# Mixture of experts: each choice sorted by itself and padded to 128, its rows fetched and added in the expert stage

## The chip, the core and the metric

One core of a Trainium2 chip runs the whole program. The metric is device time in microseconds (us); smaller is better. The five engines are named as in the profile: PE is TensorE's matrix unit and PEld its weight loads, DVE is VectorE, ACT is ScalarE, POOL is GpSimd, SP issues most plain transfers. A name with a q behind it (DVEq) is what that engine's sequencer does itself, such as loading a register.

## The reference

The input is 128 sequences of 64 tokens with 128 features, 8192 tokens. Four residual layers follow each other, each on a layer-normalized input: a spectral graph layer, a mixture of 8 experts of which each token takes its two best, a second graph layer that ends in small LSTMs, and a mixture in which each token takes one. The change is in the first mixture:

```python
gate_logits = xf @ Wg + bg
top_w, top_i = jax.lax.top_k(gate_logits, 2)
top_w = jax.nn.softmax(top_w, axis=-1)
w_dense = jnp.sum(jax.nn.one_hot(top_i, E) * top_w[..., None], axis=1)
for e in range(E):                      # E = 8, xf is 8192 x 128
    h = gelu(xf @ W1[e] + b1[e])        # 128 -> 512
    out = out + w_dense[:, e:e+1] * (h @ W2[e] + b2[e])   # 512 -> 128
```

## The kernel before

Tokens lie in `k.X`, 128 to a tile, 64 token tiles. The program is a row of blocks, each with one instruction stream per engine and a barrier behind it. The first mixture has three of them and reaches into a fourth.

**`gate0`** makes the normalized rows, stores them in device memory as `z`, and leaves masks of the first and the second choice (`k.K1`, `k.K2`) and the weights `k.W1`, `k.W2`.

**`route`** sorts. It is called with both choices together and a block of 256 (`SLOT_TILE`), so each expert's list, first and second choices mixed, is padded to a multiple of 256: 71 tiles of 256 slots at most. VectorE works out, in a chain of small steps, the slot of every token and choice (`k.seat`) and the expert of every tile (`k.expert`). Then a loop of 128 steps (64 token tiles, two choices) turns slots into a list of tokens: VectorE makes a mask of 142 columns (`ohh`, line 1211), ScalarE one of 128 (`above`, line 1230), and TensorE multiplies the two (line 1244) into one accumulator; four of each are in flight. The result is `k.sitter`, the token in each slot. `route` is called once more near the end of the program, for the last mixture: one choice, 64 steps, masks of 72 columns.

**`experts`** runs the tiles. Per tile t: GpSimd copies two columns of indices (line 1276) and starts two indirect transfers, each of 128 rows of `z` (line 1280); TensorE transposes them (line 1350); ScalarE copies the result out (line 1324); TensorE multiplies by the expert's up weights, four matmuls of 256 columns (line 1365); ScalarE applies gelu, four times 128x256 (line 1336); TensorE multiplies by the down weights (line 1380); VectorE adds a bias (line 1314), and SP stores 256 rows to `y`. TensorE's order is up(t), transpose(t+1), down(t-1). VectorE reads the expert's number into a register (lines 1289 and 1307), copies that expert's up bias and up weights for the next tile into one of two buffers (lines 1292, 1293), and does the sum of the tile before. Since a tile has one expert, there is one register load for each of the two uses.

**`gnn1`**, the second graph layer, starts by putting the mixture's result together. For each token tile GpSimd fetches two times 128 rows of `y`, first and second choices (line 1566), eight token tiles ahead; VectorE adds each, scaled, to `k.X` (lines 1578 and 1580), takes statistics (line 1585), and for every group of four token tiles works out mean and inverse deviation (lines 1591 to 1601). ScalarE normalizes (line 1650), and the layer's matmuls and gates follow, all on 16 groups.

The last stage, `experts_out`, already sorts by blocks of 128 with tiles of two halves, each with its own expert: VectorE there loads two registers per tile (line 1454) and adds per half (lines 1459, 1463). The LSTM loops stand between (lines 1742 to 1848).

## Time and profile before

| | |
|---|---|
| median of 3 runs | 1664.29 us (1664.20 to 1666.21) |
| the profiled execution | 1664.03 us |
| its span, first to last instruction | 1662.3 us |
| mean granted TensorE clock | 0.874 |
| POOL, indirect transfers of `experts` (line 1280) | 142, 975 ns each |
| POOL, indirect transfers of `gnn1` (line 1566) | 128, 1017 ns each |
| DVE, first sort's masks (line 1211) | 128, 37.6 us busy |
| ACT, gelu of `experts` (line 1336) | 284, 471 ns each |

The profile describes one execution. Its page gives each engine's busy time, the clock that TensorE was granted (1.00 is 2.4 GHz, 0.50 is 1.2 GHz) and groups of instructions by line. The trace behind it can be asked for the instructions of a stretch in order of time, for one line's instructions with the shortest, median and longest duration, and for each engine's busy time in chosen stretches. A bracket behind a row is the time for which the engine sat idle before it, and what ended the wait; "issue" means that it waited for nothing but its own sequencer. The program's blocks follow each other, so a stretch of the timeline is a stage: the first sort runs from 444 to 511 us, the expert tiles from 511 to 794, the second graph layer from 794 to 1013.

### The profile page before, as it was taken

How to read it: one execution, taken by the hardware profiler on the slowest of the kernel's cores; microseconds unless marked ns; L12 is line 12 of the kernel's file. 1: busy time of each engine (PE TensorE's matmuls, PEld its weight loads, DVE VectorE, ACT ScalarE, POOL GpSimd, SP SyncE). 2: the span in 40 equal slices, each digit the busy share in tenths (PEclk: the TensorE clock that was granted, in tenths of full speed). 3: DMA queues.
4: the chain of work that ended last, by engine and by line, in shares of the span. 5: the costliest groups of instructions: out<-in, count | busy, mean ns of one | idle time of the engine just before them, and what ended most of it. 6: DMA issues, size and time to landing. Idle time of an engine off the chain costs nothing. (4 is left out here: it accounts for less than half of the span.)

```text
span 1662.3 us, 26868 instructions
## 1 busy us (share of the span) xinstructions
PE 1245.0 (75%) x5977; PEld 885.0 (53%) x5978; DVE 839.0 (50%) x3407; ACT 767.4 (46%) x1922; POOL 599.0 (36%) x1015
## 2 busy tenths in 40 slices
PE   2444325397577999999478788999998797677776
PEld 1233314276466999998244443445444354656665
DVE  5777899856683222222567663444445533611111
ACT  3555534221175555544154444655556454533332
POOL 4666345100004655554677720000000000057775
PEclk9999855686588999999687978999998798589999
DMA  9300000001101222222111100000000232222221
GB/s 264 84 1 2 1 0 1 1 1 59 42 0 34 70 70 72 71 67 60 52 50 48 46 16 0 0 0 0 0 0 0 59 91 53 1 61 76 76 74 44
DMA packets 85697, 68.45 MB, mean 41 GB/s; under 512 B 18630, under 2 KB 74511, under 8 KB 85628
## 3 DMA queue, kind: packets, MB, share of 16 engines
q1 hardware_dynamic: 71228, 36.32, 8.6%
q0 software_dynamic: 14400, 31.39, 7.2%
q8 instruction: 21, 0.34, 0.1%
q14 instruction: 48, 0.39, 0.1%
HBM read 41.55 MB, written 26.64 MB: 41 GB/s over the span
## 5 line engine op out<-in xcount | busy, mean ns | idle before, releaser
L1431 POOL DMA_INDIRECT g_Z<-z,sitter x72 | 70.6, 980 | 519.9 <-SPq L1417 491.9
L1336 ACT ACTIVATE c_H<-ps,c_b 128x256 f32<-128x256 f32 x284 | 117.4, 471 | 131.5 <-PE ps L1365 130.7
L1280 POOL DMA_INDIRECT c_Z<-z,c_idx x142 | 138.4, 975 | 81.0 <-POOLq L1278 57.5
L1778 PE MATMUL ps<-BIG,w_ihT 128*128 x364 | 156.5, 579 | 5.4 <-ACTq L1791 5.4
L1566 POOL DMA_INDIRECT d_Y<-y,seat x128 | 130.2, 1017 | 60.3 <-issue 36.9
L1380 PE MATMUL ps<-w_dn,c_H 128*128 x1136 | 139.3, 276 | 1.5 <-ACT c_H L1336 1.5
L1365 PE MATMUL ps<-c_ZT,c_w 128*128 128x256 f32 x568 | 136.3, 383 | 1.2 <-ACT c_ZT L1324 1.2
L1380 PEld LDWEIGHTS ps<-w_dn,c_H 128*128 128x128 f32 x1136 | 132.4, 192 | 3.6 <-issue 3.4
L1778 PEld LDWEIGHTS ps<-BIG,w_ihT 128*128 128x128 f32 x364 | 69.9, 192 | 86.9 <-issue 86.9
L1483 ACT ACTIVATE g_H<-ps,bias_cols 128x256 f32<-128x256 f32 x144 | 60.4, 471 | 111.8 <-PE ps L1520 111.0
L1365 PEld LDWEIGHTS ps<-c_ZT,c_w 128*128 128x128 f32 x568 | 103.6, 192 | 13.4 <-ACT c_ZT L1324 2.1
L1786 PE MATMUL ps<-e_hs,w_hhT 128*128 128x512 f32 (+1 forms) x256 | 110.0, 572 | 0.0
L1314 DVE TENSOR_TENSOR c_ys<-ps,b_dn 128x256 f32<-128x256 f32 x71 | 30.2, 425 | 155.8 <-PE ps L1380 155.8
L1276 POOL COPY c_idx<-sitter 128x1 int32 (+1 forms) x142 | 21.6, 179 | 237.9 <-POOLq L1127 212.7
L1508 PE MATMUL ps<-w_dn,g_H 128*128 x576 | 74.2, 283 | 36.7 <-ACT g_H L1483 31.0
L1459 DVE TENSOR_TENSOR g_ys<-ps,b_dn 128x128 f32<-128x128 f32 x72 | 17.6, 286 | 157.9 <-PE ps L1508 157.9
L376 PE MATMUL ps<-h_M,h_xsc 64*128 64x63 f32 (+61 forms) x124 | 37.5, 392 | 76.7 <-POOL h_xsc L221 74.6
L1508 PEld LDWEIGHTS ps<-w_dn,g_H 128*128 128x128 f32 x576 | 68.0, 194 | 43.9 <-issue 43.9
L1438 POOL DMA_INDIRECT out_dram<-g_ys,K x72 | 72.5, 1007 | 25.7 <-issue 20.7
L376 PEld LDWEIGHTS ps<-h_M,h_xsc 64*128 64x128 f32 x124 | 30.9, 309 | 93.2 <-DVE h_M L536 85.3
L1786 PEld LDWEIGHTS ps<-e_hs,w_hhT 128*128 128x128 f32 x256 | 48.6, 190 | 56.1 <-issue 53.2
L1520 PE MATMUL ps<-g_ZT,w_up 128*128 128x256 f32 x288 | 70.2, 388 | 1.5 <-ACT g_ZT L1472 1.5
(497 smaller groups left out, 2763.7 us busy)
## 6 DMA issues: line engine op xcount, KB each, us to landing
y<-c_ys SPq DMA_DIRECT2D x71, 128.0 KB, 1.8
z<-ZB SPq DMA_DIRECT2D x32, 256.0 KB, 2.5
z<-X SPq DMA_DIRECT2D x16, 256.0 KB, 3.9
c_Z<-z,c_idx POOLq DMA_INDIRECT x142, 2.5
w_up<-in_L_ffn_W_dram SPq DMA_DIRECT2D x1, 2048.0 KB
w_dn<-in_L_ffn_W_dram SPq DMA_DIRECT2D x8, 256.0 KB
w_dn<-in_L_ffn_Wd_dram SPq DMA_DIRECT2D x8, 256.0 KB
d_Y<-y,seat POOLq DMA_INDIRECT x128, 2.5
```

The source lines that it names most:

```text
L376: pe.matmul(ps[1][:, r], xsc.to_broadcast([N, P]), M[:, r], start=True, stop=True).then_inc(s_xm, 1)
L1280: pool.indirect_dma_start(Z[u][:, h, :], None, z, bass.IndirectOffsetOnAxis(ap=idx[h][u][:, 0:1], axis=0)).then_inc(fetched[u], 16)
L1336: act.activation(H[u][:, c, :], UP[u][c // 2][:, c % 2 * SLOT_TILE:(c % 2 + 1) * SLOT_TILE], ACT.Gelu, bias=(b1[u] if w_up is not None els ...
L1365: pe.matmul(UP[u][c // 2][:, c % 2 * SLOT_TILE:(c % 2 + 1) * SLOT_TILE], (w1[u] if w_up is not None else w_up_all)[:, c * P:(c + 1) * P], ...
L1380: last = pe.matmul(Y[v][:, h * D:(h + 1) * D], H[v][:, c, h * P:(h + 1) * P], w2[:, ds(es[h % kinds] * (C * D) + c * D, D)], start=(c == 0 ...
L1431: pool.indirect_dma_start(Z[t % DEPTH][h][:, :], None, z, bass.IndirectOffsetOnAxis(ap=k.sitter[:, t * HALVES + h:t * HALVES + h + 1], axis=0)
L1438: pool.indirect_dma_start(out, bass.IndirectOffsetOnAxis(ap=k.place[:, t * HALVES + h:t * HALVES + h + 1], axis=0), ys[t % DEPTH][h][:, :] ...
L1508: last = pe.matmul(Y[u][:, h * D:(h + 1) * D], H[u][:, c, h * P:(h + 1) * P], w2[:, ds(es[h] * (C * D) + c * D, D)], start=(c == 0), stop= ...
L1520: pe.matmul(UP[u][c // 2][:, c % 2 * SLOT_TILE:(c % 2 + 1) * SLOT_TILE], k.w_up1[:, c * P:(c + 1) * P], ZT[u][:, :], start=True, stop=True ...
L1566: pool.indirect_dma_start(Y[b][f][:, :], None, y, bass.IndirectOffsetOnAxis(ap=k.seat[f][:, n:n + 1], axis=0)).then_inc(fetched[b], 16)
L1778: last = pe.matmul(view(k.ps[4 * u + j], wide, lanes), k.w_ihT[:, w, :], state(i, u, s, p, wide, lanes), start=True, stop=(s == 0))
L1786: pe.matmul(view(k.ps[4 * u + j], wide, lanes), k.w_hhT[:, w, :], view(hs[u], wide, lanes), start=False, stop=True).then_inc(fed, 1)
```

## The change

The first sort becomes a function of its own, `route_choices`. Each choice is sorted by itself, in a region of 72 blocks (`REGION`) of 128 slots; the second choice's region begins behind the first one's. Every half tile of 128 slots now has its own expert, and there are 72 tiles of 256 slots. The chain of small steps works on both choices at once, with bf16 masks for the two counting matmuls; the experts of the tiles are worked out behind the loop. In the loop, of 128 steps as before, a mask has the 72 columns of its choice's region and not 142.

`experts_in` takes the place of `experts`. Up weights and biases are copied per half, two of each per tile, and the up product is eight matmuls of 128 columns; gelu runs per half, eight times 128x128. GpSimd's stream is written out without the index copies. In tiles 0 to 35 (first choices) it starts three indirect transfers per tile: two for a tile to come, and one, into `k.BIG`, of the second half of a tile 36 later. In tiles 36 to 71 (second choices) only one transfer fetches `z` rows, and VectorE copies the other half out of `k.BIG` (`stage`). From tile 41 GpSimd fetches per tile the finished first-choice rows of two token tiles, and from tile 40 VectorE adds them to `k.X` (`combine`). `gnn1` fetches and adds second choices alone.

```diff
+REGION = -(-((B * N + E * (P - 1)) // P) // 2) * 2
+SLOTS0 = 2 * REGION * P
+def route_choices(nc, k, sem):
+            for c in range(n):
+                dve.tensor_copy(M[:, c, :, :], by_expert(choices[c])).then_inc(marks, 1)
...
+                    ts_(ohh[b][:, :], k.irow[:, c * REGION:(c + 1) * REGION], hi[:, ds(t + c * TILES, 1)], k.token[:, ds(t, 1)],
+                        ALU.is_equal, ALU.mult).then_inc(oh_ready, 1)
...
+def experts_in(nc, k, sem, z, y):
-                for h in range(HALVES):
-                    pool.tensor_copy(idx[h][u][:, :], k.sitter[:, ds(t * HALVES + h, 1)]).then_inc(copied, 1)
+            for t in range(2, NT):
+                pool.wait_ge(turned, t - 1)
+                fetch(t, 0)
+                if t < SECOND:
+                    fetch(t, 1)
+                    fetch_ahead(SECOND + t)
...
+                if t > COMBINE:
+                    for m in range(2):
+                        fetch_result(2 * (t - COMBINE - 1) + m)
...
+            def weights(t, u, freed, busy):
+                es = experts_of(dve, t)
...
+                for h in range(HALVES):
+                    last = dve.tensor_copy(w1[u][h][:, :], up_w[:, ds(es[h] * HID, HID)])
...
+                for h in range(HALVES):
+                    last = dve.tensor_copy(b1[u][h][:, :], k.b_up0[:, ds(es[h] * C, C)])
...
+            def stage(t, u):
+                dve.wait_ge(turned, t - 1)
+                dve.tensor_copy(Z[u][1][:, :], k.BIG[:, ds((t - SECOND) * P, P)]).then_inc(staged, 1)
+            def combine(m, b, r):
+                dve.wait_ge(y_in[b], r * 16)
+                dve.scalar_tensor_tensor(out=x_rows[:, ds(m * D, D)], in0=rows[b][:, :], scalar=k.W1[:, ds(m, 1)],
+                                         in1=x_rows[:, ds(m * D, D)], op0=ALU.mult, op1=ALU.add).then_inc(used, 1)
+            def biased(t, u, r):
+                es = experts_of(dve, t)
+                dve.wait_ge(dn, t + 1)
...
-                for f in range(2):
-                    pool.indirect_dma_start(Y[b][f][:, :], None, y,
+                pool.indirect_dma_start(Y[b][:, :], None, y,
...
-                link(stt(out=k.X[:, n, :], in0=Y[b][0][:, :], scalar=k.W1[:, n:n + 1], in1=k.X[:, n, :],
-                         op0=ALU.mult, op1=ALU.add))
```

On VectorE the loop over expert tiles reads before as follows, one tile of it (ISA is a sequencer's step on registers, TENSOR_LOAD a register load).

```order
L1289 ISA
L1289 TENSOR_LOAD expert
L1289 ISA x2
L1292 ISA
L1292 COPY c_b<-bias_cols 128x4
L1293 ISA
L1293 COPY c_w<-w_up 128x512
L1307 REGISTER_ALU
L1307 TENSOR_LOAD expert
L1307 ISA x2
L1314 ISA
L1314 TENSOR_TENSOR c_ys<-ps,b_dn 128x256
```

In the changed kernel a tile among the second choices begins on VectorE with two loads and then reads:

```order
L1483 ISA
L1483 COPY c_w_0_0<-w_up 128x512
L1483 ISA
L1483 COPY c_w_0_1<-w_up 128x512
L1488 ISA
L1488 COPY c_b_0_0<-bias_cols 128x4
L1488 ISA
L1488 COPY c_b_0_1<-bias_cols 128x4
L1493 ISA
L1493 COPY c_Z_1<-BIG 128x128
L1497 ISA
L1497 SCALAR_TENSOR_TENSOR X<-c_rows,W,X 128x128
```

After a second such add it ends, on the same engine, with two more loads and two sums, of which the first is shown:

```order
L1419 TENSOR_LOAD expert
L1419 ISA x3
L1419 TENSOR_LOAD expert
L1419 ISA x2
L1504 REGISTER_ALU
L1506 ISA
L1506 TENSOR_TENSOR c_ys<-ps,b_dn 128x128
```

So on VectorE two register loads and three operations per tile became four loads and nine operations.

On GpSimd a tile, in its loop, was two index copies and two transfers:

```order
L1276 ISA
L1276 COPY c_idx_1<-sitter 128x1
L1276 ISA
L1276 COPY c_idx_1<-sitter 128x1
L1280 DMA c_Z<-z,c_idx_1 128x128 x2
```

It now reads, at a first-choice tile:

```order
L1424 DMA c_Z_0<-z,sitter 128x128
L1424 DMA c_Z_1<-z,sitter 128x128
L1430 DMA BIG<-z,sitter 128x128
L1424 DMA c_Z_0<-z,sitter 128x128
L1424 DMA c_Z_1<-z,sitter 128x128
```

The third transfer is the half fetched ahead, and the index copies are gone. Late in the second choices a tile is one transfer of `z` and two of `y`.

## Rows read from the trace of the kernel before

**Rows 1.** The page, part 1: busy us (share of the span) xinstructions, each engine.

```profile
PE 1245.0 (75%) x5977; PEld 885.0 (53%) x5978; DVE 839.0 (50%) x3407; ACT 767.4 (46%) x1922; POOL 599.0 (36%) x1015
```

**Rows 2.** Busy time by stretch: window, us, each engine, granted clock, DMA share, GB/s.

```profile
444.00:465.00 21.00, 4.26 (x6) 1.85 (x6) 15.73 (x35) 0.20 (x1) 0.00 (x0) 0.50 0.00 0
465.00:510.00 45.00, 41.87 (x258) 36.50 (x258) 37.71 (x129) 41.49 (x128) 0.00 (x0) 0.93 0.00 0
...
527.00:787.00 260.00, 258.45 (x1783) 238.66 (x1782) 67.69 (x205) 131.96 (x343) 150.43 (x266) 1.00 0.27 68
...
835.00:989.00 154.00, 120.74 (x415) 64.80 (x416) 109.96 (x441) 69.26 (x136) 99.02 (x95) 0.84 0.16 41
```

**Rows 3.** Timeline, sort ahead of its loop: start, us, engine, line, [idle before <-releaser].

```profile
463.14 0.73 DVE L1200 TENSOR_REDUCE r_ef<-r_te 1x71 f32<-1x568 f32 x1
```

**Rows 4.** Timeline, first sort's loop, ScalarE.

```profile
466.40 42.54 ACT L1230 ACTIVATE r_above<-irow,r_before_lo 128x128 f32<-128x128 f32 x124 [0.32 <-PE ps L1244]
```

**Rows 5.** Timeline, second sort's loop, ScalarE.

```profile
1428.80 26.98 ACT L1230 ACTIVATE t_above<-irow,t_before_lo 128x128 f32<-128x128 f32 x64 [19.09 <-DVEq L1206]
```

**Rows 6.** Line 1244, the loops' matmuls: duration ns min/median/max.

```profile
L1244 PE MATMUL ps<-r_ohh,r_above x256: 282/284/605, 465.4 to 509.3; 128*128 128x142 f32 x128
...
L1244 PE MATMUL ps<-t_ohh,t_above x128: 421/421/489, 1429.4 to 1456.5; 128*128 128x72 f32 x128
```

**Rows 7.** Busy time by stretch, inside the two loops; columns as in rows 2.

```profile
480.00:508.00 28.00, 26.08 (x173) 22.24 (x171) 24.38 (x86) 26.94 (x86) 0.00 (x0) 1.00 0.00 0
1433.00:1456.00 23.00, 23.00 (x110) 23.00 (x110) 15.75 (x54) 21.42 (x54) 0.00 (x0) 0.50 0.00 0
```

**Rows 8.** Timeline, one tile of the mixture before; columns as in rows 3.

```profile
602.50 1.89 PE L1365 MATMUL ps<-c_ZT,c_w 128*128 128x256 f32 x8
602.91 0.42 DVE L1314 TENSOR_TENSOR c_ys<-ps,b_dn 128x256 f32<-128x256 f32 x1 [2.00 <-PE ps L1380]
...
603.56 1.70 ACT L1336 ACTIVATE c_H<-ps,c_b 128x256 f32<-128x256 f32 x4 [1.76 <-PE ps L1365]
603.78 0.17 DVE L1292 COPY c_b<-bias_cols 128x4 f32 x1 [0.45 <-issue]
603.90 0.43 DVE L1293 COPY c_w<-w_up 128x512 f32 x1
...
604.44 1.95 PE L1380 MATMUL ps<-w_dn,c_H 128*128 x16
...
605.16 0.38 ACT L1324 ACTIVATE c_ZT<-ps 128x256 f32<-128x256 f32 x1
...
606.23 1.03 PE L1365 MATMUL ps<-c_ZT,c_w 128*128 128x256 f32 x4
```

**Rows 9.** Line 1454, VectorE's two register loads for one tile of the last stage.

```profile
L1454 DVEq TENSOR_LOAD <-expert x2: 298/300/303, 1474.7 to 1475.3; - x2
```

**Rows 10.** Timeline, last stage, VectorE on 128-column tiles.

```profile
1474.15 0.49 DVE L1459 TENSOR_TENSOR g_ys<-ps,b_dn 128x128 f32<-128x128 f32 x2 [14.93 <-PE ps L1508]
1474.55 0.60 DVE L1463 SCALAR_TENSOR_TENSOR g_ys<-g_ys,g_Z 128x128 f32<-128x128 f32 x2
```

**Rows 11.** Timeline, second graph layer, GpSimd's gathers.

```profile
797.66 0.94 POOL L1566 DMA_INDIRECT d_Y<-y,seat  x1 [0.30 <-issue]
...
798.91 0.94 POOL L1566 DMA_INDIRECT d_Y<-y,seat  x1 [0.30 <-issue]
```

**Rows 12.** Timeline, second graph layer, VectorE's work on one token tile.

```profile
910.57 0.35 DVE L1580 SCALAR_TENSOR_TENSOR X<-d_Y,W,X 128x128 f32<-128x128 f32 x1
...
910.96 0.29 DVE L1585 BATCH_NORM_STATS2 st<-X 128x6 f32<-128x128 f32 x1
911.17 0.33 DVE L1578 SCALAR_TENSOR_TENSOR X<-d_Y,W,X 128x128 f32<-128x128 f32 x1
```

**Rows 13.** Line 1601, last step of a group's statistics, and who waited for it.

```profile
L1601 DVE SCALAR_TENSOR_TENSOR mean<-gm,rstd x13: 161/161/164, 843.1 to 988.8; 128x4 f32<-128x4 f32 x13
...
  ACT ZB L1650: 45.2, 13
```

More of the change, by code:

```diff
@@ L55 @@
 DEPTH, BEHIND = 4, 4
+Y_RING = 8
 ORDER = (1, 0, 2, 3)
@@ L203, in _ @@
             pool.wait_ge(s_const, CONSTS - 1)
-            pool.affine_select(out=k.upper[:, :], in_=k.upper[:, :], compare_op=ALU.is_ge, fill=1.0, base=0,
+            pool.affine_select(out=k.upper[:, :], in_=k.upper[:, :], compare_op=ALU.is_ge, fill=0.0, base=0,
                                pattern=[[-1, P]], channel_multiplier=1).then_inc(s_const, 1)
@@ new lines, in paired @@
+def paired(eng, step, first, stop):
+    with eng.Fori(0, (stop - first) // 2) as i:
+        for j in range(2):
+            step(i * 2 + (first + j), j, i + first // 2, first)
+def experts_in(nc, k, sem, z, y):
+    staged, w_ready, b_ready, turned, turned_sb, up, gelu, dn, y_ready, used = (
+        sem("c_" + n) for n in "staged w b turned turned_sb up gelu dn y used".split())
+    HALVES = SLOT_TILE // P
+    z_in = [[sem(f"c_z{u}{h}") for h in range(HALVES)] for u in range(2)]
+    ahead = [sem(f"c_ahead{n}") for n in range(2)]
+    y_in = [sem(f"c_y{b}") for b in range(Y_RING)]
+    stored = [sem(f"c_stored{u}") for u in range(2)]
@@ L1385, in _ @@
+            for m in range(2 * (NT - COMBINE - 1), TILES):
+                fetch_result(m)
         @block.sync
@@ new lines, in _, with turn_out, step @@
+        @block.scalar
+        def _(act):
+            def turn_out(t, u):
+                act.wait_ge(turned, t + 1)
+                act.activation(ZT[u][:, :], TR[u][:, 0:SLOT_TILE], ACT.Copy).then_inc(turned_sb, 1)
+            def step(t, u, r, first):
+                act.wait_ge(b_ready, t + 1)
+                if not (isinstance(t, int) and t < 2):
+                    act.wait_ge(dn, t - 1)
+                for c in range(C):
+                    if c % 2 == 0:
+                        act.wait_ge(up, t * PER + (c + 2) * HALVES)
+                    for h in range(HALVES):
+                        o = c % 2 * SLOT_TILE + h * P
+                        act.activation(H[u][:, c, h * P:(h + 1) * P], UP[u][c // 2][:, o:o + P], ACT.Gelu,
+                                       bias=b1[u][h][:, c:c + 1]).then_inc(gelu, 1)
+                if not (isinstance(t, int) and t == NT - 1):
+                    turn_out(t + 1, 1 - u)
+            turn_out(0, 0)
+            for t in range(2):
+                step(t, t, 0, 0)
+            paired(act, step, 2, NT - 2)
+            for t in range(NT - 2, NT):
+                step(t, t % 2, t // 2, 0)
@@ new lines, in _, with turn, down, step @@
+        @block.tensor
+        def _(pe):
+            w2 = k.w_dn0[:, :, :, :].rearrange("p e c d -> p (e c d)")
+            def turn(t, u, r, first):
+                pe.wait_ge(z_in[u][0], r * 16 + 16)
+                if first < SECOND:
+                    pe.wait_ge(z_in[u][1], r * 16 + 16)
+                else:
+                    pe.wait_ge(staged, t - (SECOND - 1))
+                if not (isinstance(t, int) and t < 2):
+                    pe.wait_ge(turned_sb, t - 1)
+                for h in range(HALVES):
+                    last = pe.transpose(TR[u][:, h * P:(h + 1) * P], Z[u][h][:, :], k.ident[:, :])
+                last.then_inc(turned, 1)
+            def down(t, u):
+                es = experts_of(pe, t)
+                pe.wait_ge(gelu, t * PER + PER)
+                if not (isinstance(t, int) and t < 2):
+                    pe.wait_ge(y_ready, t - 1)
+                for h in range(HALVES):
+                    for c in range(C):
+                        last = pe.matmul(Y[u][:, h * D:(h + 1) * D], H[u][:, c, h * P:(h + 1) * P],
+                                         w2[:, ds(es[h] * (C * D) + c * D, D)], start=(c == 0), stop=(c == C - 1))
+                last.then_inc(dn, 1)
+            def step(t, u, r, first):
+                known = isinstance(t, int)
+                if not known or t < NT:
+                    pe.wait_ge(turned_sb, t + 1)
+                    pe.wait_ge(w_ready, t + 1)
+                    if not known or t >= 2:
+                        pe.wait_ge(gelu, (t - 1) * PER)
+                    for c in range(C):
+                        for h in range(HALVES):
+                            o = c % 2 * SLOT_TILE + h * P
+                            pe.matmul(UP[u][c // 2][:, o:o + P], w1[u][h][:, c * P:(c + 1) * P], ZT[u][:, h * P:(h + 1) * P],
+                                      start=True, stop=True).then_inc(up, 1)
+                if not known or t < NT - 1:
+                    turn(t + 1, 1 - u, r + u, first)
+                if not known or t >= 1:
+                    down(t - 1, 1 - u)
+            def one(t):
+                step(t, t % 2, t // 2, t + 1)
+            turn(0, 0, 0, 0)
+            for t in range(4):
+                one(t)
+            paired(pe, step, 4, SECOND - 2)
+            for t in range(SECOND - 2, SECOND):
+                one(t)
+            paired(pe, step, SECOND, NT - 2)
+            for t in range(NT - 2, NT + 1):
+                one(t)
```

341 lines of the change are left out of this document (212 added, 129 removed).

## The prediction

> **What bounds the kernel now.** The page's first part [rows 1] names no single bound: TensorE is busy 75% of the span and the others half of it or less. The program is a row of stages with barriers, so I read busy time stage by stage, since a microsecond counts only where the stage's own limit moves. The reader should see three limits. In the expert tiles TensorE is busy 258.45 of 260 us at full clock [rows 2]: it is the bound, and the timeline of one tile shows nothing else near it. One tile's up product starts at 602.50 and the next one's at 606.23 [rows 8], 3.73 us per tile; 71 tiles take 265 us of the 283 between 511 and 794, and the rest is start and tail. In the sort's loop no engine is full (TensorE 41.87, ScalarE 41.49, VectorE 37.71 of 45 us [rows 2]): three engines hand four buffers round, and a step takes 42.54/124 = 0.343 us [rows 4]. In the second graph layer GpSimd looks like the bound, since 128 gathers at 1.25 us start to start [rows 11] are 160 us. It is not: the 13 groups from 843.1 to 988.8 come every 145.7/12 = 12.1 us [rows 13], where eight gathers take 10.0. The period belongs to a chain through VectorE's adding and statistics and ScalarE, which waits 45.2 us in these 13 groups for the last step of the statistics [rows 13].
>
> **The sort.** Ahead of the loop VectorE is busy 15.73 of 21 us [rows 2], so this part costs what VectorE's list costs. The experts of the tiles move behind the loop; the reduction among them is 0.73 us [rows 3] and the four steps some 1.9. Copying and subtracting totals fall away (1.4), both choices' small steps are shared, and a second scan and a wider fill come in (about 2). I take 3.5 us off ahead of the loop and put 1 back behind it, where the expert list still waits for a one-lane reduction: **-2.5**, between -4 and +2.
>
> The loop keeps its 128 steps; only the mask goes from 142 columns to 72. The trace has such a loop, the second sort's, with the same three instructions. It is not faster but slower: 26.98/64 = 0.42 us a step [rows 5], its matmuls 421 ns against 284 [rows 6]. The reason stands in the windows [rows 7]: the first loop runs at clock 1.00 while TensorE is busy 26.08 of 28 us, the second stays at 0.50, that is 1.2 GHz, though TensorE is busy 23.00 of 23. Both begin at the slow level; the wide one rises, the narrow one never does. The changed loop is the narrow one twice over, so I cost it by that row: 128 x (0.42 - 0.343) = **+10**. If the clock rises all the same it is -2 (ScalarE's and VectorE's share stays), which is the other bound.
>
> The Trainium skill, TensorE: Matmul & The Clock Gate, Part 1, speaks against this term: the slow state is the default and activity releases it, so a TensorE busy without a break should be let up. By that rule the sum would be 12 us less. The row of the second sort disagrees, since there TensorE shows no idle time and the clock stays at 0.50; I go by the row, and keep the rule's result as a rival.
>
> **Start of the tiles.** The two index copies ahead of the first gather go, **-1**.
>
> **The expert tiles.** TensorE first: sixteen passes of 128 columns take 1.95 us and eight of 256 columns 1.89 [rows 8], so splitting the up product by halves adds 0.06 a tile, 3.79. ScalarE: the first gelu starts 1.06 after the up product; eight of 128 columns cost between 1.7 us (time by columns) [rows 8] and 2.7 (as the 128-column masks, 0.343 each) [rows 4], and the copy out 0.38. That ends 3.1 to 4.2 after the start; I take 3.7, just covered. If that cover is gone the tile grows to 4.2. GpSimd: three transfers at 1.25 are 3.75, covered too.
>
> VectorE is the one that was idle, and it is where I see the new bound. Its list per tile, start to start, in a second-choice tile: from a sum to the first copy was 0.87 with one register load (602.91 to 603.78) [rows 8], and a second load adds 0.6 (starts 1474.7 and 1475.3) [rows 9], so 1.47. Two weight copies, 0.43 long each, about 0.38 apart, 0.76. Two bias copies at 0.12 [rows 8], 0.25. The copy out of the big buffer has no row: a quarter of the columns of the weight copy, between 0.17 and 0.3, I take 0.2. Two scaled adds, 0.26 apart (two in 0.60) [rows 10], 0.52. Then two loads again before the sums can start, 1.35, and the second sum 0.2 behind the first (two in 0.49) [rows 10]. That is 4.75; a load runs beside the operation just handed over, for which I take off 0.25: **4.5 us**. Without the staged copy and the adds it is 4.03, less 0.15: **3.9 us**, already above TensorE's 3.79. VectorE is in order, so behind a late load stand the weights that TensorE waits for. The sum: 40 tiles x 3.9 + 32 x 4.5 = 300 us against 265, **+35**. Bounds: if nothing overlaps, 4.1 and 4.9, +56; if the loads are hidden altogether, TensorE sets 72 x 3.79 = 273, +8. I stand nearer to the middle since rows 8 show a load exposed even when VectorE has time (0.45 us idle, put down to issue).
>
> **The second graph layer.** GpSimd halves its gathers, but that is off the chain except at the start: the first group needs four gathers and not eight, 4 x 1.25 = 5, and the next two groups are no longer held at 10.0; 7 together. In each later group four linked adds go: one token tile now takes 0.39 from an add to the statistics and 0.21 from there to the next (910.57, 910.96, 911.17) [rows 12], 0.60, and the removed add was 0.37 more; four are 1.5 us per group. What is late next is TensorE: the stretch runs at clock 0.84 [rows 2], so in some groups its matmuls are slow and would become the limit. I count 1.0 per group for 13 groups, 13, so **-20**, between -12 and -27.
>
> **Sum.** -2.5 + 10 - 1 + 35 - 20 = +21.5 us. On the profiled execution's span that is 1662.3 to 1683.8; its own time, 1664.03, is 0.26 under the median of the runs, 1664.29, and 1.7 lie outside the span. So the median becomes 1664.3 + 21.5 = **1686 us**.
>
> **The rivals.**
> *The sort's clock rises* (the rule above). For it: the first sort's loop did rise to the full clock. Against it: the same narrow loop in this trace did not in 27 us. 12 us less: 1674.
> *VectorE keeps pace.* Place: every expert tile; mechanism: its register loads run beside its copies and adds instead of after them. It decides once VectorE's round in the second choices is under TensorE's 3.79. For it: its busy time in the tiles before is 67.69 of 260 us [rows 2], and by durations alone the new list is 2.7 us (2 x 0.43 + 2 x 0.17 + 0.2 + 2 x 0.35 + 2 x 0.29). Against: the exposed load of rows 8. The tiles then cost +8, and the sum is -2.5 + 10 - 1 + 8 - 20 = -5.5: 1659, faster than before. With the sort's clock risen as well it is 1647.
> *The tile chains add up.* TensorE waits for the staged half in mid tile and then still has its own two register loads ahead of the down product, so VectorE's and TensorE's delays follow each other: tiles by the upper bound, +56, 1707.
> That the change does not do what it says would show as unchanged gather counts; the order of instructions excludes it.
>
> **How the numbers follow.** Forecast 0.50, sort's clock alone 0.15, VectorE keeps pace 0.22, both 0.05, chains add up 0.08. A measurement of this kernel can tell about 0.2%, 3.3 us, from no change. Faster: both (0.05) and most of the case at 1659 (0.15), 0.20. Same: the rest of that case and a little of the forecast's lower edge, 0.09. Slower: 0.71. The range leaves out the two far cases: 1654 to 1702. It takes in half and more of the case at 1659 and, above, a forecast with 4.7 us per late tile and only 12 us won in the graph layer.
>
> **What the profile after would show.** Right: the sort's loop at clock 0.50 and 54 us; expert tiles 3.9 us apart before tile 36 and 4.4 to 4.6 behind tile 40, with TensorE idle ahead of the up product and the wait put down to VectorE's copies; VectorE's idle time there put down to issue; graph-layer groups 10.6 to 12 us apart. Wrong: tiles at 3.8 us with TensorE over 97% busy to the end (then VectorE kept pace), a loop of 42 us, or groups of the graph layer under 10 us, which would mean that gathers had been in its chain after all.

## The result and the profile after

| | before | after |
|---|---|---|
| median | 1664.25 us (6 runs, 1660.95 to 1666.21) | 1682.35 us (6 runs, 1680.24 to 1685.54) |
| ratio, 95% interval | | 1.0111 [1.0096, 1.0127] |
| the profiled execution's span | 1662.3 us | 1679.3 us |
| mean granted TensorE clock | 0.874 | 0.871 |

The changed kernel is 1.1% slower. The difference of the spans, 17.0 us, is explained below by stages. The landmarks are the first and last starts that the trace gives for single lines. Before the change (ScalarE's masks in the first sort, gathers of the tiles, gathers of the graph layer, last step of each group's statistics, the LSTM's first products):

```profile
L1230 ACT ACTIVATE r_above<-irow,r_before_lo x128: 384/387/403, 464.8 to 508.6; 128x128 f32<-128x128 f32 x128
...
L1280 POOL DMA_INDIRECT c_Z<-z,c_idx x142: 940/964/1398, 512.8 to 776.9; - x142
...
L1566 POOL DMA_INDIRECT d_Y<-y,seat x128: 938/944/1712, 793.9 to 967.4; - x128
...
L1601 DVE SCALAR_TENSOR_TENSOR mean<-gm,rstd x16: 161/161/164, 809.5 to 988.8; 128x4 f32<-128x4 f32 x16
...
L1778 PE MATMUL ps<-BIG,w_ihT x364: 539/592/1217, 1013.6 to 1265.8; 128*128 x182
```

The same five after it:

```profile
L1364 ACT ACTIVATE r_above<-irow,r_before_lo x128: 385/401/402, 459.9 to 513.8; 128x128 f32<-128x128 f32 x128
...
L1424 POOL DMA_INDIRECT c_Z<-z,sitter x108: 938/944/1246, 519.4 to 816.6; - x108
...
L1793 POOL DMA_INDIRECT d_Y<-y,seats x64: 938/942/1051, 835.9 to 984.5; - x64
...
L1826 DVE SCALAR_TENSOR_TENSOR mean<-gm,rstd x16: 161/161/165, 846.1 to 1008.8; 128x4 f32<-128x4 f32 x16
...
L2003 PE MATMUL ps<-BIG,w_ihT x364: 539/592/1215, 1031.1 to 1282.9; 128*128 x182
```

| stretch | before | after | difference | forecast |
|---|---|---|---|---|
| up to the first mask of the sort's loop | 464.8 | 459.9 | -4.9 | -3.5 |
| loop, first to last mask | 43.8 | 53.9 | +10.1 | +10 |
| from there to the first gather of the tiles | 4.2 | 5.6 | +1.4 | 0 |
| tiles, to the first gather of the layer | 281.1 | 316.5 | +35.4 | +35 |
| graph layer, to the LSTM's first product | 219.7 | 195.2 | -24.5 | -20 |
| from there to the end | 648.7 | 648.2 | -0.5 | 0 |
| sum | | | +17.0 | +21.5 |

Busy time by stretch, after (columns as in rows 2): the sort's loop, tiles of the first choices, tiles of the second choices, the graph layer.

```profile
461.00:515.00 54.00, 54.00 (x255) 54.00 (x254) 40.38 (x127) 49.88 (x125) 0.00 (x0) 0.50 0.00 0
...
535.00:668.00 133.00, 130.53 (x1122) 125.98 (x1121) 47.39 (x199) 80.89 (x297) 95.12 (x98) 1.00 0.35 82
...
680.00:816.00 136.00, 128.32 (x1035) 117.95 (x1034) 61.68 (x268) 74.26 (x273) 88.88 (x90) 1.00 0.26 72
...
862.00:1005.00 143.00, 115.14 (x443) 64.09 (x442) 92.88 (x379) 74.04 (x144) 42.86 (x46) 0.90 0.08 22
```

In the loop TensorE is busy all of the time at half clock, where rows 2 had clock 0.93. In the late tiles TensorE has come down to 94% (128.32 of 136 us, after 130.53 of 133 in the early ones), and VectorE with 61.68 of 136 looks far from full. What holds these tiles is only seen in the timeline. Late tiles after the change (columns as in rows 3):

```profile
724.15 0.49 DVE L1506 TENSOR_TENSOR c_ys<-ps,b_dn 128x128 f32<-128x128 f32 x2 [0.91 <-issue]
...
726.59 0.76 DVE L1483 COPY c_w<-w_up 128x512 f32 x2 [1.95 <-issue]
...
727.62 2.05 PE L1605 MATMUL ps<-c_ZT,c_w 128*128 128x128 f32 x16 [0.68 <-DVE c_w L1483]
...
729.45 0.49 DVE L1506 TENSOR_TENSOR c_ys<-ps,b_dn 128x128 f32<-128x128 f32 x2 [1.29 <-issue]
...
732.26 2.05 PE L1605 MATMUL ps<-c_ZT,c_w 128*128 128x128 f32 x16 [0.35 <-DVE c_w L1483]
...
733.88 0.49 DVE L1506 TENSOR_TENSOR c_ys<-ps,b_dn 128x128 f32<-128x128 f32 x2 [1.07 <-issue]
...
738.22 0.49 DVE L1506 TENSOR_TENSOR c_ys<-ps,b_dn 128x128 f32<-128x128 f32 x2 [0.92 <-issue]
```

VectorE's pauses are put down to issue, each of them where two registers are loaded, and TensorE stands idle until the weights are copied (0.68 and 0.35). From sum to sum it is 4.43 us (729.45 to 733.88) and 4.34 (to 738.22), the next is 4.29, but 5.30 in the tile before them. The longer one is where VectorE's loop of four tiles turns: it branches at 724.4, between a sum and the next loads, and again at 742.7, four tiles on. The loads themselves, by line (the row counts two, first and last start):

```profile
L1419 DVEq TENSOR_LOAD <-expert x2: 300/308/315, 729.7 to 730.4; - x2
```

A load's record is 0.31 us long, but the next one starts 0.6 to 0.7 later.

The spacing of tiles comes from VectorE's sums, of which a tile has two records. Since the tiles between two turns of the loop differ, each window holds sixteen intervals, that is four turns. "Early" are tiles 10 to 26, of first choices, and "late" tiles 46 to 62, where everything early runs. After the change:

```profile
L1506 DVE TENSOR_TENSOR c_ys<-ps,b_dn x34: 280/286/292, 575.3 to 639.7; 128x128 f32<-128x128 f32 x34
...
L1506 DVE TENSOR_TENSOR c_ys<-ps,b_dn x34: 280/287/293, 724.2 to 797.7; 128x128 f32<-128x128 f32 x34
```

The last record is the second half of its tile and starts 0.2 later than the first half, so the early tiles are (64.4 - 0.2)/16 = 4.01 us apart and the late ones (73.5 - 0.2)/16 = 4.58. The forecast had 3.9 and 4.5. The spacings of the changed kernel and its variants below are worked out in this way; where a window has another count, it is given.

### The profile page after: what moved, and what is told of

Its sections match the earlier page's. It is cut to its first block and busy times, and to the rows that moved or that the text cites. A ratio compares the mean times of both kernels' runs of the same rounds, so it can differ in the third digit from the quotient of the medians.

```text
span 1679.3 us, 29694 instructions
## 1 busy us (share of the span) xinstructions
PE 1270.0 (76%) x6578; PEld 928.4 (55%) x6580; DVE 878.5 (52%) x3661; ACT 815.8 (49%) x2215; POOL 573.7 (34%) x875
## 5 line engine op out<-in xcount | busy, mean ns | idle before, releaser
L1557 ACT ACTIVATE c_H<-ps,c_b 128x128 f32<-128x128 f32 x576 | 156.7, 383 | 125.3 <-PE ps L1605 125.3
L1424 POOL DMA_INDIRECT c_Z<-z,sitter x108 | 105.1, 973 | 289.8 <-POOLq L1263 220.7
L1605 PE MATMUL ps<-c_ZT,c_w 128*128 128x128 f32 x1152 | 145.7, 280 | 10.0 <-DVE c_w L1483 6.6
L1591 PE MATMUL ps<-w_dn,c_H 128*128 x1152 | 145.8, 280 | 2.6 <-ACT c_H L1557 1.5
L1605 PEld LDWEIGHTS ps<-c_ZT,c_w 128*128 128x128 f32 x1152 | 135.8, 194 | 16.3 <-issue 13.0
L1483 DVE COPY c_w<-w_up 128x512 f32 x144 | 57.6, 442 | 104.9 <-PE ps L1605 56.6
L1793 POOL DMA_INDIRECT d_Y<-y,seats x64 | 60.4, 944 | 102.3 <-DVE X L1805 81.1
L1506 DVE TENSOR_TENSOR c_ys<-ps,b_dn 128x128 f32<-128x128 f32 x144 | 35.2, 286 | 83.9 <-PE ps L1591 55.6
```

Of the source, the lines that this page charges most:

```text
L1424: pool.indirect_dma_start(Z[t % 2][h][:, :], None, z, bass.IndirectOffsetOnAxis(ap=k.sitter[:, t * HALVES + h:t * HALVES + h + 1], axis=0) ...
L1557: act.activation(H[u][:, c, h * P:(h + 1) * P], UP[u][c // 2][:, o:o + P], ACT.Gelu, bias=b1[u][h][:, c:c + 1]).then_inc(gelu, 1)
L1591: last = pe.matmul(Y[u][:, h * D:(h + 1) * D], H[u][:, c, h * P:(h + 1) * P], w2[:, ds(es[h] * (C * D) + c * D, D)], start=(c == 0), stop= ...
L1605: pe.matmul(UP[u][c // 2][:, o:o + P], w1[u][h][:, c * P:(c + 1) * P], ZT[u][:, h * P:(h + 1) * P], start=True, stop=True).then_inc(up, 1)
```

## The experiments

The theory after the result: late tiles are held by VectorE's in-order list of register loads, the sort's loop by TensorE's clock, which stays low while its products are narrow, and the layer gains by itself. The main rival for the tiles was TensorE's own list: it too loads two registers per tile now, ahead of the down product. Kernels without an interval were run once; they are compared by their traces.

**The sort's mask widened.**

```diff
-        ohh = [mine(f"ohh{b}", [P, REGION]) for b in range(DEEP)]
+        ohh = [mine(f"ohh{b}", [P, n * REGION]) for b in range(DEEP)]
-                    ts_(ohh[b][:, :], k.irow[:, c * REGION:(c + 1) * REGION], hi[:, ds(t + c * TILES, 1)], k.token[:, ds(t, 1)],
+                    ts_(ohh[b][:, :], k.irow[:, 0:n * REGION], hi[:, ds(t + c * TILES, 1)], k.token[:, ds(t, 1)],
-                    pe.matmul(LIST[:, c * REGION:(c + 1) * REGION], above[b][:, :], ohh[b][:, :],
+                    pe.matmul(LIST[:, 0:n * REGION], above[b][:, :], ohh[b][:, :],
```

> The changed kernel with masks of 144 columns in the sort's loop in place of 72, everything else as it is. Theory (TensorE keeps the slow clock in this loop because its products are narrow): the clock rises to 1.00 inside the loop as it did before the change, a step takes 0.34 us in place of 0.427, the loop 44 us in place of 54, and the kernel is 10 us faster than the changed one, near 1672. Rival (the loop is slow for another reason, such as two choices side by side or two regions of one accumulator): the clock stays at 0.50, 144 columns then cost more than 72, a step 0.5 us or more, and the kernel is 10 us or more slower than the changed one, 1692 or above. Tiles and graph layer as in the changed kernel.

Measured: 1671.46 us, ratio to before 1.0051 [1.0034, 1.0068]. Line 1381's products in the changed kernel:

```profile
L1381 PE MATMUL ps<-r_ohh,r_above x256: 421/421/489, 460.5 to 514.9; 128*128 128x72 f32 x128
```

and with the wide mask, with a window inside its loop:

```profile
L1381 PE MATMUL ps<-r_ohh,r_above x256: 286/286/608, 460.3 to 503.4; 128*128 128x144 f32 x128
...
475.00:500.00 25.00, 23.38 (x153) 19.84 (x152) 21.77 (x77) 24.09 (x77) 0.00 (x0) 1.00 0.00 0
```

Twice the columns take 43.1 us in place of 54.4, at clock 1.00. The two choices still alternate, so that part of the rival falls. A product now covers the whole accumulator and not one of its two regions, so this run alone does not clear the regions; the second sort does. It has one choice and one region, has the slow clock with 72 columns as well [rows 7], and loses it when widened (see "The second sort widened as well"). The narrow product with its slow clock is the cause. Why this TensorE, busy without a break, is not given the full clock stays open: the edit changed the width and with it everything that the width changes, and no run separates those.

**Registers kept on VectorE.** The sum takes the expert's number from the register that the weight copy loaded two steps earlier:

```diff
+            held = [[dve.alloc_register(f"held{j}{h}") for h in range(HALVES)] for j in range(4)]
+            def kept(j):
+                return [dve.snap(held[j][h], min_val=0, max_val=E - 1) for h in range(HALVES)]
-            def weights(t, u, freed, busy):
-                es = experts_of(dve, t)
+            def weights(t, u, freed, busy, j):
+                for h in range(HALVES):
+                    dve.reg_load(held[j][h], k.expert[0:1, ds(t * HALVES + h, 1)])
+                es = kept(j)
...
-            def biased(t, u, r):
-                es = experts_of(dve, t)
+            def biased(t, u, r, j):
+                es = kept(j)
```

> The changed kernel, with VectorE keeping an expert's number in a register from the weight copy to the sum two steps later: two register loads per tile and not four. Theory (VectorE's register loads are the bound of the late tiles): VectorE's round falls by 2 x 0.65 = 1.3 us, so tiles of the second choices come 3.9 to 4.0 us apart in place of 4.55, 32 x 0.6 = 19 us less; tiles of the first choices gain 0 to 0.2 each, 0 to 8 us. In all 1655 to 1664. Rival 1 (TensorE's own two register loads ahead of the down product are the bound): no more than 5 us less, 1677 or above. Rival 2 (the data operations of VectorE and the staged half are the bound): the same, since no data operation goes.

Measured: 1662.56 us, ratio 1.0001 [0.9991, 1.0011]; late and early tiles:

```profile
L1513 DVE TENSOR_TENSOR c_ys<-ps,b_dn x34: 279/286/293, 717.7 to 780.3; 128x128 f32<-128x128 f32 x34
...
L1513 DVE TENSOR_TENSOR c_ys<-ps,b_dn x34: 278/286/293, 574.9 to 638.5; 128x128 f32<-128x128 f32 x34
...
L1485 DVEq TENSOR_LOAD <-expert x2: 299/316/332, 721.7 to 722.1; - x2
```

Late tiles fall from 4.58 to 3.90, with every data operation in place: the theory holds, the rivals fall. The last row shows that the edit did a second thing. Loaded in this form two loads start some 0.4 us apart and not 0.6 to 0.7, and no test of the value's range follows them; so VectorE's list lost more than the two loads, and how much each part gave isn't separated. By the price of a load that an added one shows below (0.65 us), the two loads alone would do: 4.58 - 1.30 = 3.28 is an estimate well under 3.90. Early tiles stay at 3.96, so something else holds them once VectorE's loads are gone.

**One load on TensorE.**

```diff
-                es = experts_of(pe, t)
+                es = [pe.value_load(k.expert[0:1, ds(t * HALVES, 1)], min_val=0, max_val=E - 1)] * HALVES
```

> The changed kernel with one register load on TensorE per tile and not two: both halves are multiplied by the down weights of the first half's expert, so the second half's expert is left out there. Theory (VectorE's loads are the bound of the late tiles, TensorE's only a small part of the early ones): the second choices' tiles stay at 4.5 us, those of the first choices fall from 4.0 to 3.85, 40 x 0.15 = 6 us less, 1676. Rival 1 (TensorE's loads are the bound in both): both kinds fall to 3.8, 16 to 30 us less.

Measured: 1678.29 us, span 1676.5, 2.8 less than the changed kernel's. Late tiles 4.57, early ones 4.02: nothing gained in either by itself, against the 0.15 a tile that was expected in the early ones. So in the changed kernel as it is TensorE's second load holds neither kind of tile. Some 1.5 of the 2.8 us come in the tiles between the two kinds.

**Both together.**

> The two edits before together: kept registers on VectorE, one load on TensorE (the second half's expert left out of the down product). Theory: the two costs lie on different engines and both go, tiles 3.80 apart throughout, as TensorE's own work allows; the tile stage takes 282 to 287 us in place of 316.5, the kernel 1648 to 1653. If the tiles stay at 3.95 or more, a third cost (eight small gelus and the copy out behind them) holds them.

Measured: 1653.37 us, span 1651.7. Early tiles, then late ones:

```profile
L1513 DVE TENSOR_TENSOR c_ys<-ps,b_dn x34: 279/286/293, 573.4 to 634.2; 128x128 f32<-128x128 f32 x34
...
L1513 DVE TENSOR_TENSOR c_ys<-ps,b_dn x34: 278/286/292, 712.2 to 773.1; 128x128 f32<-128x128 f32 x34
```

Both kinds are 3.79 apart, what TensorE's own passes need; between 575 and 635 us it is busy all of the time (columns as in rows 2):

```profile
575.00:635.00 60.00, 60.00 (x541) 60.00 (x540) 24.85 (x96) 38.55 (x143) 45.37 (x49) 1.00 0.32 86
```

So the early tiles have two limits of nearly the same length. VectorE's list holds them at 4.01; with its loads gone TensorE's second load holds them at 3.96, and only with both gone do they fall to 3.79. The tile stage takes 288.4 us (519.7 to 808.1), 1.4 above what was expected; two tiles where the first choices end take 4.48 and 5.33.

**One load more, on VectorE** (added to the changed kernel):

```diff
             def weights(t, u, freed, busy):
+                dve.value_load(k.expert[0:1, ds(t * HALVES, 1)], min_val=0, max_val=E - 1)
                 es = experts_of(dve, t)
```

> The changed kernel with one more register load per tile on VectorE, ahead of the weight copy. Theory (in the tiles of the second choices VectorE's list of loads is the bound, and a load costs 0.65 to 0.7 us of it): those tiles go from 4.53 to 5.2, 32 x 0.7 = 22 us. In the tiles of the first choices, where taking two loads away changed little, VectorE's list is close behind the limit: it becomes the limit, 4.02 to 4.3 or more, 10 to 25 us. In all 1714 to 1730. Rival (VectorE is not the bound, the kept registers helped through something else): under 1690.

Measured: 1724.33 us. Early, then late:

```profile
L1507 DVE TENSOR_TENSOR c_ys<-ps,b_dn x34: 280/286/293, 580.8 to 656.0; 128x128 f32<-128x128 f32 x34
...
L1507 DVE TENSOR_TENSOR c_ys<-ps,b_dn x34: 280/292/292, 751.8 to 835.7; 128x128 f32<-128x128 f32 x34
```

Early 4.69 (from 4.01), late 5.23 (from 4.58): a load whose record is 0.3 us long costs 0.68 and 0.65 a tile, 42 us in all. That is the distance at which one load follows another, so in both kinds of tile VectorE's list is the limit, and the early ones are no exception.

**One load more, on TensorE** (added to the kernel before):

```diff
+                    if w_up is not None:
+                        pe.value_load(k.expert[0:1, ds(t - 1, 1)], min_val=0, max_val=E - 1)
                     es = [pe.value_load(k.expert[0:1, ds(t * kinds + (h - kinds), 1)], min_val=0, max_val=E - 1)
```

> The kernel before with one more register load per tile on TensorE ahead of the down product, so that it loads two as the changed kernel does. It prices TensorE's second load where nothing else limits. Theory, from the two runs with one load taken away: 0.10 to 0.13 us a tile, 71 x 0.12 = 8 us, tiles 3.85 apart, 1671 to 1673. If it costs its whole length of 0.7 us, tiles at 4.4 and 1710; if it is hidden, no change.

Measured: 1669.09 us beside 1664.39. Between 545 and 665 us, with the added load and in the kernel before:

```profile
L1314 DVE TENSOR_TENSOR c_ys<-ps,b_dn x31: 424/425/426, 546.3 to 662.6; 128x256 f32<-128x256 f32 x31
```

```profile
L1314 DVE TENSOR_TENSOR c_ys<-ps,b_dn x32: 424/425/426, 546.4 to 662.9; 128x256 f32<-128x256 f32 x32
```

116.3/30 = 3.88 against 116.5/31 = 3.76: the same load costs TensorE 0.12 us a tile on the mean. The cost is not spread over the tiles. In this window seven of eight come at the old distances, 3.84 and 3.63 in turn, and the eighth takes about a microsecond more, such as the tile whose sum stands 4.78 behind the one before it. TensorE and its weight loads stand idle ahead of the down product there:

```profile
614.90 2.05 PE L1382 MATMUL ps<-w_dn,c_H 128*128 x16 [0.89 <-ACT c_H L1336]
617.09 0.42 DVE L1314 TENSOR_TENSOR c_ys<-ps,b_dn 128x256 f32<-128x256 f32 x1 [3.36 <-PE ps L1382]
```

The kernel before shows a faint form of it at the same tiles (3.88 in place of 3.63); why it is every eighth stays open. That the other seven pay nothing fits the trace of the changed kernel. TensorE's sequencer loads its two registers at 728.1 and 728.9, while the up product that it handed over before runs from 727.62 to 729.67:

```profile
L1419 PEldq TENSOR_LOAD <-expert x2: 297/302/308, 728.1 to 728.9; - x2
```

The tile stage grew by 6.7 us (512.8 to 800.6).

**The split alone.** In the changed kernel nothing is fetched or added early:

```diff
-            for t in range(SECOND, SECOND + 2):
-                fetch_ahead(t)
...
                 fetch(t, 0)
-                if t < SECOND:
-                    fetch(t, 1)
-                    fetch_ahead(SECOND + t)
-                if t == COMBINE + 1:
...
+                fetch(t, 1)
...
-                step(s, s % 4, s // 4, s >= SECOND - 2, COMBINE <= s < NT)
+                step(s, s % 4, s // 4, False, False)
```

and `gnn1` as before the change.

> The changed kernel without anything early: tiles of the second choices fetch both halves themselves, and the graph layer fetches and adds both choices as before the change (7 token tiles ahead and not 8, for space). What is left of the change is the sort and the tiles of two experts. Theory: all tiles come 3.95 to 4.02 apart as those of the first choices do now, 72 x 4.0 = 288 and 18 for start and tail, 306 us in place of 281 before; the graph layer as before, 220; the sort 6.5 us longer. In all 1664 + 25 + 6.5 = 1695, 13 us slower than the changed kernel, so the early adds earn more (24.5 in the layer) than they cost (32 x 0.5 = 16 in the tiles), but little. Rival (the sum of early work costs more than it earns): under 1682.

Measured: 1687.01 us, span 1685.3. All tiles are 4.00 apart, the early ones too, though they start no third gather here; so the third gather does not hold them. The stage takes 298.9 us, 7 less than expected, because I had taken too much for start and tail. The landmarks:

```profile
L1424 POOL DMA_INDIRECT c_Z<-z,sitter x144: 938/944/1246, 519.3 to 800.8; - x144
...
L1780 POOL DMA_INDIRECT d_Y<-y,seats x128: 940/944/1709, 818.2 to 998.0; - x128
...
L1992 PE MATMUL ps<-BIG,w_ihT x364: 538/592/1215, 1037.3 to 1289.3; 128*128 x182
```

So the +35.4 of the tile stage are 17.8 for the split (298.9 - 281.1) and 17.6 for the early work (316.5 - 298.9). The layer without early adds takes 219.1, with them 195.2. The early work earns 23.9 and costs 17.6; the sort and the split cost the rest.

**The layer's change alone**, in the kernel before:

```diff
-                for f in range(2):
-                    pool.indirect_dma_start(Y[b][f][:, :], None, y,
-                                            bass.IndirectOffsetOnAxis(ap=k.seat[f][:, n:n + 1], axis=0)
+                pool.indirect_dma_start(Y[b][:, :], None, y,
+                                        bass.IndirectOffsetOnAxis(ap=k.seat[1][:, n:n + 1], axis=0)
...
-                link(stt(out=k.X[:, n, :], in0=Y[b][0][:, :], scalar=k.W1[:, n:n + 1], in1=k.X[:, n, :],
-                         op0=ALU.mult, op1=ALU.add))
```

> The kernel before with the changed graph layer: it fetches and adds second choices alone, and the first choices' results are left out of the sum. It measures the layer's gain by itself. Theory (the layer's gain is four fewer linked adds per group and a shorter start, and does not depend on the tiles): 22 to 25 us less, 1640 to 1643. Rival (part of the gain comes from the changed order of rows or the state that the tile stage leaves): 15 us or less.

Measured: 1638.63 us, 25 less than the kernel before beside it (1663.68). Its layer, from 793.0 to 988.2:

```profile
L1565 POOL DMA_INDIRECT d_Y<-y,seat x64: 938/943/1051, 793.0 to 941.0; - x64
...
L1775 PE MATMUL ps<-BIG,w_ihT x364: 539/592/1217, 988.2 to 1240.4; 128*128 x182
```

That is 195.2 us, to a tenth what the changed kernel's layer takes. The gain is the layer's own. The run takes away gathers and adds together and so cannot tell which of them gives it.

**Wide mask and kept registers.** Both edits above.

> The changed kernel with both edits that each worked alone, masks of 144 columns in the sort's loop and VectorE's kept registers. They lie in different stages, so by theory they add up: span 1679.3 - 10.5 - 18.1 = 1650.7, time 1652.5, 0.6% faster than the kernel before. If they share something, more than 1656.

Measured: 1651.09 us, ratio 0.9931 [0.9917, 0.9945]. They add up.

**And the experts in pairs.** One small step behind the sort's loop packs the two experts of a tile, and each engine loads one number and takes it apart:

```diff
+            both = k.expert[:, :].rearrange("p (t h) -> p t h", h=2)
+            link(stt(out=k.pair[:, :], in0=both[:, :, 1], scalar=float(E), in1=both[:, :, 0], op0=ALU.mult, op1=ALU.add))
...
-            return [eng.value_load(k.expert[0:1, ds(t * HALVES + h, 1)], min_val=0, max_val=E - 1) for h in range(HALVES)]
+            return split(eng, eng.value_load(k.pair[0:1, ds(t, 1)], min_val=0, max_val=E * E - 1))
+        def split(eng, v):
+            return [eng.snap(v & (E - 1), min_val=0, max_val=E - 1), eng.snap((v >> 3) & (E - 1), min_val=0, max_val=E - 1)]
```

> As the wide mask with kept registers, and the experts of a tile's two halves packed into one number by one more small step behind the sort's loop, so that TensorE and VectorE each load one register per tile and take it apart with register arithmetic. Theory (the load itself is the price; arithmetic is small): TensorE's share as in the run with one load, 9.5 us less than with kept registers alone, less what the arithmetic and the added step take, 1 to 3: 1643 to 1648. Rival (register arithmetic costs as much as a load): 1652 to 1656, no gain.

Measured: 1642.93 us, ratio 0.9876 [0.9861, 0.9891]. Late tiles (91.1 - 0.2)/24 = 3.79 apart:

```profile
L1517 DVE TENSOR_TENSOR c_ys<-ps,b_dn x50: 291/292/293, 691.4 to 782.5; 128x128 f32<-128x128 f32 x50
```

That is the same 3.79 as with the loads left out, so taking the number apart costs nothing that shows; the load was the price. The theory had 1643 to 1648.

**The second sort widened as well**, masks, accumulator and zeros of 144 columns (`wide` is 144):

```diff
-        ohh = [mine(f"ohh{b}", [P, cols_]) for b in range(DEEP)]
+        ohh = [mine(f"ohh{b}", [P, wide]) for b in range(DEEP)]
-                    dve.tensor_scalar(ohh[b][:, :], k.irow[:, 0:cols_], hi[c][:, ds(t, 1)], k.token[:, ds(t, 1)],
+                    dve.tensor_scalar(ohh[b][:, :], k.irow[:, 0:wide], hi[c][:, ds(t, 1)], k.token[:, ds(t, 1)],
-                    pe.matmul(LIST[:, 0:cols_], above[b][:, :], ohh[b][:, :], start=False, stop=False).then_inc(oh_used, 1)
+                    pe.matmul(LIST[:, 0:wide], above[b][:, :], ohh[b][:, :], start=False, stop=False).then_inc(oh_used, 1)
```

> The run with wide mask, kept registers and packed pairs, and the second sort's loop (near the end of the program) with masks of 144 columns too in place of 72. It asks the same question of the clock at another place. Theory (narrow products keep TensorE at the slow clock): this loop rises to 1.00 as well, 64 steps at 0.34 to 0.35 in place of 0.42, about 4 to 5 us less if it rises early in its 27 us: 1638 to 1640. Rival (the loop is too short, or the clock depends on the place): it stays at 0.50 and the added columns cost 64 x 0.13 = 8 us, 1651.

Measured: 1639.82 us, ratio 0.9854 [0.9837, 0.9872]. The middle of this loop and its products:

```profile
1414.00:1430.00 16.00, 14.99 (x99) 12.84 (x98) 13.97 (x49) 15.41 (x49) 0.00 (x0) 0.99 0.00 0
...
L1248 PE MATMUL ps<-t_ohh,t_above x128: 286/286/607, 1409.4 to 1431.8; 128*128 128x144 f32 x128
```

It takes 22.4 us where [rows 6] had 27.1. This is the fastest version, 1.5% under the kernel before. Its interval and that of the version without this edit overlap (between 0.9861 and 0.9872), so by the times alone its 3 us are not certain; the loop's own rows are.

**Without the fetch ahead**, in the version with wide mask, kept registers and pairs: late tiles fetch both halves themselves.

> The run with wide mask, kept registers and packed pairs, but tiles of the second choices fetch both halves themselves and nothing is fetched into the big buffer; the first choices' results are still fetched and added in these tiles. Theory (GpSimd becomes the bound, four gathers at 1.25 us start to start): from tile 41 on tiles are 5.0 apart in place of 3.79, 31 x 1.2 = 37 us, and the first choices' tiles gain 0.08 each: 1642.9 + 34 = 1677. Rival (the early fetch is not needed): under 1650.

Measured: 1682.16 us. Late tiles are 5.09 apart (the mean of 21 from 693 to 800 us; single ones vary), early ones 3.79. GpSimd's timeline in the late tiles:

```profile
742.44 0.94 POOL L1429 DMA_INDIRECT c_Z<-z,sitter  x1 [0.30 <-issue]
743.68 0.95 POOL L1442 DMA_INDIRECT c_rows<-y,seats  x1 [0.30 <-issue]
744.93 0.94 POOL L1442 DMA_INDIRECT c_rows<-y,seats  x1 [0.30 <-issue]
```

Four gathers every 1.25 us without a pause are 5.0: GpSimd is the bound, and the fetch ahead is what makes the early adds possible. The 0.08 that the early tiles were expected to gain is not there: they are 3.79 apart with the third gather and without it. It came from taking a mean over two slow tiles at the end of the first choices, 4.73 and 5.19 in the version with the early fetch, which are 3.79 each here. That is 2.3 us once and not a limit of every tile; what makes them slow isn't shown.

## Why the prediction was right, point by point

**The sum.** +21.5 forecast, +17.0 measured on the spans; the median is 3.6 us below the forecast of 1686 and well inside the range, on the forecast's own case. The nearly exact +35 of the tiles has a share of luck. From the first sum to the last it is 297.5 us:

```profile
L1506 DVE TENSOR_TENSOR c_ys<-ps,b_dn x144: 280/287/294, 534.9 to 832.6; 128x128 f32<-128x128 f32 x144
```

Of this the first forty intervals, to 696.9, took 162.0 where 40 x 3.9 is 156, and the other thirty-one took 135.5 where 31 x 4.5 is 139.5, since the last five, behind VectorE's loop, come only 3.9 to 2.2 apart. So the first kind of tile was taken too short and the second, as a whole, too long.

**Ahead of the loop** -4.9 where I took -3.5, **behind it** +1.4 where I took 1 back and 1 off. The index copies were no microsecond: from the end of the list of tokens to the first gather it is 1.26 us now and was 1.74. And the one-lane reduction is longer with 144 entries and stands ahead of the list's last step:

```profile
516.18 1.33 DVE L1351 TENSOR_REDUCE r_ef<-r_te 1x144 f32<-1x1152 f32 x1
...
517.80 0.31 DVE L1354 TENSOR_SCALAR sitter<-ps 128x144 int32<-128x144 f32 x1
```

**The loop.** +10.1 measured, +10 forecast. Costing it by the second sort's row was right, and two runs confirm the mechanism in both sorts. The Trainium skill, TensorE: Matmul & The Clock Gate, Part 1, says that a busy array is released to the full clock. The trace disagrees for narrow products: TensorE was busy 54.00 of 54 us at clock 0.50, while the wide loop, busy only 23.38 of 25, ran at 1.00. The rival of 0.15 fell.

**Late tiles.** 4.58 measured, 4.5 forecast; late weights, pauses put down to issue, and TensorE waiting for copies all show. Two sizes were off against each other. The list was added up to 4.75, with 1.35 for the second pair of loads that no row gave, and cut to 4.5 for overlap; without a turn of the loop it is 4.43, 4.34 and 4.29. The turn itself, 0.9 in every fourth tile, had no term. That the two nearly cancel is luck. The upper bounds of 4.1 and 4.9 stand above the list's own 4.03 and 4.75, and no row gives the difference. "VectorE keeps pace" and "both" fell, and "tile chains add up" did too, since TensorE's second load is hidden behind VectorE's delay there (4.58 and 4.57 with and without it).

**Early tiles.** 4.01 measured, 3.9 forecast. The reason holds for the kernel as it is: one load less on TensorE changes nothing, one more on VectorE costs nearly its whole length. Here too the turn of VectorE's loop had no term. Around it (it branches at 607.7) a tile takes 4.63, and the three others take 4.01, 3.67 and 3.75:

```profile
607.44 0.49 DVE L1506 TENSOR_TENSOR c_ys<-ps,b_dn 128x128 f32<-128x128 f32 x2 [1.04 <-PE ps L1591]
609.92 0.81 DVE L1483 COPY c_w<-w_up 128x512 f32 x2 [1.99 <-PE ps L1605]
612.07 0.49 DVE L1506 TENSOR_TENSOR c_ys<-ps,b_dn 128x128 f32<-128x128 f32 x2 [1.20 <-PE ps L1591]
...
L1419 DVEq TENSOR_LOAD <-expert x2: 311/422/534, 608.1 to 608.9; - x2
```

The pause of 1.99 ahead of the copies is put down to TensorE, whose up product had ended at 608.92; VectorE's own second load ran from 608.9 to 609.4 and the test of its value's range to 609.7. So the sign that the forecast named, idle time put down to issue, shows in the late tiles alone.

What the sum did not contain is the limit right behind. I took TensorE's need as 3.79; with its second register load it is 3.96, as the run with kept registers shows. In the changed kernel its weight loads pause ahead of every second down product, the one after TensorE's own loop of two tiles has turned (it branches at 598.1 and 606.1), and not ahead of the one between:

```profile
601.28 1.86 PEld L1591 LDWEIGHTS ps<-w_dn,c_H 128*128 128x128 f32 x16 [0.32 <-issue]
...
609.20 1.86 PEld L1591 LDWEIGHTS ps<-w_dn,c_H 128*128 128x128 f32 x16 [0.31 <-issue]
```

Half of 0.31 is 0.16 a tile, near the 3.96 - 3.79 = 0.17 that the load costs in the run with kept registers. Busy time could not tell the two limits apart; only taking away one, the other and both did.

**The graph layer.** -24.5 against -20. The start gave 5.4 (15.6 to 10.2 us from first gather to first mean) where I took 7. The groups come 162.7/15 = 10.85 us apart, inside what I named, and not 11.95: 1.10 a group over 15 intervals is 16.6, where I counted 13 of 1.0. The remaining 2.5 lie behind the last mean, which I had not priced. The term was mis-sized. That it belongs to the layer is shown by the run with unchanged tiles. That it comes from the adds and not from the gathers was not tested by itself; for it speaks that in the kernel before no engine's wait between 843 and 990 us is put down to the landing of one of these gathers.

## What to carry to other kernels

When work is split finer, count what each engine's sequencer has to do per piece, register loads above all, and not the busy time: VectorE was busy 45% and yet the bound. An engine that spends its idle time on its own sequencer's work while another waits for it is the bound, also where the profile puts that idle time down to somebody else, as in the early tiles. A change that loses as a whole can hold parts that win: here the early adds paid 24 us in the layer, and with one register load per tile and wide masks the same plan is 1.5% faster than the kernel before instead of 1.1% slower.

## What the runs showed of the hardware

- Products of 72 columns kept TensorE at clock 0.50 through 54 us without idle time; products of 144 columns in the same loop ran at 1.00 and took 286 ns a record in place of 421. Doubling a product's width made it faster, in two places of the program. The cause within the chip stays open.
- One register load, 0.3 us long in the record, cost VectorE 0.65 to 0.68 us a tile where its list was the limit. TensorE paid 0.12 on the mean: nothing in seven tiles of eight, where its sequencer loads while products handed over before still run, and about 1 us in the eighth. Without the test of its range a load was followed by the next after some 0.4 us and not 0.6 to 0.7.
- A turn of VectorE's loop made its tile 0.9 us longer (5.30 beside 4.43, 4.34 and 4.29 in the late tiles).
- The Trainium skill, DMA: Bandwidth & Descriptors, Latency and other measured facts, gives a tensor load a floor of some 600 ns. The record here is 300 ns; the spacing of two loads with their range test, 0.6 to 0.7 us, is near that figure, and 0.4 without it is below; for this kernel the measured figures count.
- Two limits of nearly equal length hide each other. In the early tiles neither edit alone gained more than 0.05 us a tile, and together they gained 0.22.
